# Moving the input loads of a two-layer convolution block from SyncE's queue to ScalarE's

## The diff under test

SyncE's `period` issues stores alone. ScalarE gets `loads`, which waits until the place is finished and issues its four loads in a row. It is called after the evictions of the unit in which the place's last eviction stands in either table, and for the image's last place after its last eviction and before `cross`.

```diff
-LOADS_AT = (1, 1, 0, 2)
@@ sync
-                waiting = []
                 for e in range(EVICTS):
-                    pc = e // 4
-                    if e % 4 == 3 and (more if pc < MID else after):
-                        sp.wait_ge(mm_done, n * EVICTS + (e + 1))
-                        if pc == MID:
-                            sp.wait_ge(scales_ready, (n + 1) * 4 + 2)
-                        waiting += [(g, AT[k], 1 if pc < MID else 2) for g, k in sorted(LOADS[pc], key=lambda i: AT[i[1]])]
-                    for _ in range(LOADS_AT[e % 4]):
-                        if waiting:
-                            g, q, later = waiting.pop(0)
-                            load(g, q, n + later, wrap + later)
                     store(e // 2, e % 2)
-                for g, q, later in waiting:
-                    load(g, q, n + later, wrap + later)
@@ scalar
+            def loads(n, wrap, pc):
+                later = 1 if pc < MID else 2
+                act.wait_ge(mm_done, n * EVICTS + (4 * pc + 4))
+                for g, k in sorted(LOADS[pc], key=lambda item: AT[item[1]]):
+                    act.dma_start(xs[:, slot(g, AT[k], wrap + later), :], x[n + later, g, AT[k]]).then_inc(x_in[g][AT[k]], 16)
@@ scalar, period
                         if earlier:
                             empty(n - 1, wrap - 1, EVICTS - 1)
+                            if prepares:
+                                loads(n - 1, wrap - 1, POS - 1)
                         if products:
                             cross(n)
 ...
                     for e in OUT_ACT.get(i, ()) if products else ():
                         empty(n, wrap, e)
+                    for e in OUT_ACT.get(i, []) + OUT_DVE.get(i, []) if products else ():
+                        if e % 4 == 3 and (e < 4 * MID or after):
+                            loads(n, wrap, e // 4)
```

More of the change, by code:

```diff
@@ L233, in param, with period @@
                 sp.dma_start(dst, src).then_inc(params_in, 16)
-            def period(n, wrap, more, after):
+            def period(n):
                 def store(s, m):
@@ L269, in _ @@
                 load(g, q, 1, 1)
-            period(0, 0, True, True)
+            period(0)
             with sp.Fori(0, LOOPS) as turn:
                 for c in range(1, UNROLL + 1):
-                    period(sp.snap(turn * UNROLL + c), c, True, True)
+                    period(sp.snap(turn * UNROLL + c))
             for n in range(LOOPS * UNROLL + 1, BATCH):
-                period(n, n % UNROLL, n + 1 < BATCH, n + 2 < BATCH)
+                period(n)
             for m in range(2):
```

## The program it belongs to

```python
def reference(x, ...):
    # _gn: group norm with 32 groups over channels and pixels of one image
    x = x + L0(_gn(x))   # channels 0-63: Haar transform, a depthwise 3x3, 1x3 or 3x1 filter on one band each,
                         # inverse Haar; channels 64-255 pass; then silu(y * scale + shift)
    x = x + L1(_gn(x))   # W = softplus(P) * mask + 1e-3 * eye;  einsum('oi,bihw->bohw', W, x)
    return x
```

## The kernel as it stood

| | before |
|---|---|
| median of 3 runs | 2312.09 us |
| profiled execution, own time | 2306.29 us |
| its span in the trace | 2304.5 us |
| TensorE busy | 1913.4 us (83%) |
| VectorE busy | 1907.7 us (83%) |
| ScalarE busy | 1671.6 us (73%) |
| GpSimd busy | 1377.6 us (60%) |
| HBM read and written | 269.34 MB and 268.44 MB |
| DMA queue of loads and stores | 64.8% of 16 engines' span |

### Its profile

The page is one execution under the profiler, slowest core; times in us unless marked ns, Lnnn a source line. Parts: engine busy times, 40 slices in busy tenths (PEclk is TensorE's granted clock), DMA queues, the critical chain, the costliest instruction groups (busy, mean ns, idle before and its releaser), DMA issues.

```text
span 2304.5 us, 35074 instructions
## 1 busy us (share of the span) xinstructions
PE 1913.4 (83%) x8608; PEld 855.1 (37%) x8608; DVE 1907.7 (83%) x4329; ACT 1671.6 (73%) x2368; POOL 1377.6 (60%) x1574
## 2 busy tenths in 40 slices
PE   0009989898998979889898988989798998989899
PEld 0004434343443434334343433434343443434354
DVE  6878988988889888988899898889888898898600
ACT  1767778777877758778687877868687887868733
POOL 4866667584765647566675856667485666748100
PEclk9999999999998989999999999999999999989999
DMA  7305767676775757777676766767677776767334
GB/s 307 146 0 204 288 221 274 224 274 224 264 286 209 266 201 253 259 256 272 212 284 229 276 236 248 267 214 285 222 260 252 256 279 217 275 225 274 137 146 155
DMA packets 214176, 540.28 MB, mean 234 GB/s; under 512 B 16448, under 2 KB 17344, under 8 KB 213952
## 3 DMA queue, kind: packets, MB, share of 16 engines
q1 hardware_dynamic: 213952, 537.84, 64.8%
HBM read 269.34 MB, written 268.44 MB: 233 GB/s over the span
## 4 chain that ended last, share of the span: by engine, by line
DVE 33%; PE 30%; issue 13%; DMA 11%; ACT 5%; DVEq 3%; POOLq 2%; SPq 2%; POOL 1%; ACTq 0%
PE mm L315 30%; DVE bnst L569 11%; DMA xs<-in_x 10%; DVE xs L639 7%; DVE stage L647 3%; ACT silu L384 3%; DVE sm L531 2%; DVE cpad L580 2%; DVEq L607 2%; POOLq L450 2%; DVE st L608 1%; DVE silu L534 1%; ACT junk L358 1%; SPq L239 1%; POOL lv L451 1%
## 5 line engine op out<-in xcount | busy, mean ns | idle before, releaser
L315 PE MATMUL mm<-xs,lhs 64*128 64x512 f32 x8192 | 1866.0, 611 | 42.2 <-ACT stage L350 20.8
L315 PEld LDWEIGHTS mm<-xs,lhs 64*128 64x128 f32 x8192 | 810.3, 193 | 1026.0 <-issue 894.4
L639 DVE SCALAR_TENSOR_TENSOR xs<-xs,silu 128x1024 f32<-128x1024 f32 x512 | 614.3, 1211 | 89.3 <-ACT silu L384 69.7
L569 DVE BATCH_NORM_STATS2 bnst<-xs 128x6 f32<-128x512 f32 x1024 | 634.1, 680 | 57.7 <-DMA xs<-in_x 56.4
L454 POOL TENSOR_TENSOR u<-u,lv 128x512 f32<-128x512 f32 x512 | 650.7, 1271 | 42.7
L384 ACT ACTIVATE silu<-xs,pas_b,pas_s 128x1024 f32<-128x1024 f32 x384 | 456.2, 1199 | 231.3 <-DVE pas_b L632 165.6
L350 ACT ACTIVATE stage<-mm,bias 128x1024 f32<-128x1024 f32 x347 | 381.7, 1105 | 285.6 <-PE mm L315 256.6
L358 ACT ACTIVATE junk<-xs 128x1024 bf16<-128x1024 f32 x512 | 537.7, 1050 | 59.6 <-DVE xs L639 48.4
L451 POOL TENSOR_SCALAR lv<-cpad,cn 128x512 f32<-128x512 f32 x512 | 354.5, 692 | 89.9 <-issue 89.9
L485 POOL TENSOR_SCALAR lv<-xs,cn 128x512 f32<-128x512 f32 x128 | 89.4, 699 | 379.8 <-DMA xs<-in_x 225.5
L381 ACT ACTIVATE silu<-u,acts 128x256 f32<-128x256 f32 x512 | 258.6, 555 | 35.3 <-DVE xs L639 29.5
(11 more groups left out here) (63 smaller groups left out, 347.0 us busy)
## 6 DMA issues: line engine op xcount, KB each, us to landing
xs<-in_x SPq DMA_DIRECT2D x512, 512.0 KB, 5.1
out_x<-stage SPq DMA_DIRECT2D x512, 512.0 KB, 3.5
stage<-in_P_t SPq DMA_DIRECT2D x1, 256.0 KB, 6.3
stage<-in_mask_t SPq DMA_DIRECT2D x1, 256.0 KB, 6.6
stage<-in_eye_t SPq DMA_DIRECT2D x1, 256.0 KB, 6.8
cn<-in_params SPq DMA_DIRECT2D x1, 111.0 KB, 6.1
```

Source lines behind the costliest of these rows:

```text
L315: last = pe.matmul(mm[m][:, bank * HALF:(bank + 1) * HALF], lhs[lanes, g, out_columns(g, m)], xs[lanes, slot(g, q, wrap), h * HALF:(h + 1) ...
L569: last = dve.bn_stats(bnst[:, g % 2, 2 * q + h, :], chunk_of(g, q, wrap)[:, h * HALF:(h + 1) * HALF])
L639: dve.scalar_tensor_tensor(out=x1, in0=x1, scalar=1.0, in1=silu[:, (i % 2) * CHUNK:(i % 2 + 1) * CHUNK], op0=ALU.mult, op1=ALU.add, accum_ ...
```

## Forecast, written ahead of the run

The prediction saw no saturated engine, only order as the bound: VectorE's statistics, their loads, evictions and the weights at the image's start. It summed 2312 + 21 (weights) + 15 (silus) - 20 (stores, third loads) = 2328 us, range 2285 to 2385.

## Timing with the edit

New time over old: 1.1126, so slower.

The changed kernel takes 2572.31 us (median of 4 runs, 2565.49 to 2579.34) against 2311.35 us of the kernel before (median of 4, one run more than above, 2306.15 to 2319.34): a ratio of 1.1126, 95% interval 1.1074 to 1.1178. It is slower by 261 us, about 16 us per image.

What follows compares the result with a forecast made beforehand.

Steps and rivals of the forecast that it cites:

- later weights at the image's start: Image's start: four issues between last eviction and weight scaling push it 1.9 us; TensorE's first output 1.4 us later, 21 us at most.
- four issues cost about 1.9 us: ScalarE's queue: two loads together cost the issuing engine 0.94 us, four about 1.9 us, 15 us of ScalarE per image.
- most of it falls into time when ScalarE waits anyway: ScalarE's issue time mostly falls where it now waits, since VectorE waits for it only 3.0 us per image.
- late silus cost 15 us in all: Elsewhere than the image's start, late silus on ScalarE may cost 1 us per image, 15 us.
- stores no longer stand behind loads: SyncE's queue: stores are freed of loads, but all waits for them are 50 us in the run, few decisive.
- stores and earlier third loads give back perhaps 20 us: Gain set against the costs in the sum: stores and third loads that come earlier return perhaps 20 us.
- the last load lands 10 to 11 us after the place is finished: Each place's four loads: last issued about 2.3 us earlier, but four at once need 5.8 us, so landing stays 10 to 11 us.
- the first two leave 2 us later: At a finished place, the first two loads leave about 2 us later than before.
- The way to a faster kernel that the prediction named: Third and fourth loads land 2 us earlier at three places per image, weights' delay hidden: near 2270 us; faster by over 0.5%: 0.25.

## Looking back

### Why the prediction was wrong

The prediction was 2328 us (2285 to 2385). The time was 2572.31 us against 2311.35 us before. The direction was right, but by luck in the main: the largest term that made the forecast slower, later weights at the image's start, was worth some 10 us, and the causes that count pointed nowhere or the other way in the sum. The main cause of the 261 us is what was put into ScalarE's order of work: four issues at each of eight places per image, and a wait for the finished place that holds ScalarE up above all at one of the eight. With only those waits and four tiny loads at each place added to the kernel before, it took 2440.29 us (+5.7%). The second cause is the order of loads against stores: with SyncE sending the four loads of a place at once ahead of its store, and nothing else changed, it took 2404.64 us (+4.2%). Both together, on one queue, took 2488.32 us (+7.8%).

- The prediction held that four issues cost about 1.9 us, 15 us of ScalarE per image, that most of it falls into time when ScalarE waits anyway, and that late silus cost 15 us in all. The duration was right (1.97 us for four, median). That idle time would absorb it was wrong: the issues alone, without a wait for the place, took the kernel to 2364.72 us, 58 us above the kernel before on that chip (+2.4%). ScalarE was idle 633 us in the span before, but that does not tell whether it was idle at the eight points where the issues stand, ahead of a silu that VectorE soon needs. In the kernel with those issues VectorE's additions waited 119.8 us for the plain silus, before 69.7 us. That this wait was short before (3.0 us in the image that the prediction looked at) says how seldom VectorE waited, and not how late a silu may come.
- The sum had no term for the wait for the finished place. This is the step that failed. Before, SyncE waited for it and had nothing else to do but stores of later evictions. ScalarE has silus behind it. At six of the eight places ScalarE has evicted the place's last product or a later one itself, so the wait is met when it comes. At the fifth and sixth place the last eviction is VectorE's. At the sixth ScalarE comes only a little early; at the fifth it comes well ahead and stands: 6.0 us in the mean in the changed kernel, and a silu waited up to 8.7 us for "issue", where the longest such wait before was 1.2 us. With the wait added to the issues the time went from +2.4% to +5.7%, 70 to 77 us, and the idle time ahead of the silu behind this one place went from 14.6 to 96.5 us.
- The prediction said that stores no longer stand behind loads, and that stores and earlier third loads give back perhaps 20 us. Wrong in sign and size. Evictions waited 50 us for stores before and 182 us after. A store issued 1.04 us after the first of four loads landed in 8.08 us, where the median of all is 3.5 us; the 90 stores issued within 4 us after three loads landed in 8.3 us (median), and with such a burst on one queue, ahead of the stores, they took 7.8 us. Moving the loads to a queue of their own did not keep the DMA engines free: loads and stores held them for about the same time, 64.8% of 2304.5 us (1493 us) in one queue and 58.4% of 2576.7 us (1505 us) in two. The Trainium skill ("DMA: Bandwidth & Descriptors", section "Issuing engines are not separate DMA queues") says that DMAs of whichever engine run on the same 16 DMA engines and interleave, and a second issuer saves only the sequencer's time. The trace agrees, and here that sequencer time was moved to an engine that could not spare it. With two staging buffers a late store stops the second eviction after it, and then TensorE (waits for evictions 29.8 us before, 179.9 us after). With only a quarter of each store's bytes written, the changed kernel took 2445.82 us and the kernel before 2258.04 us, one run each: about 73 us of the 261 us go with those bytes.
- The prediction said that the last load lands 10 to 11 us after the place is finished, as before, and that the first two leave 2 us later. The landing was about right: 11.1 us in the median over all places, before 12.1 us. But the late first loads were taken as harmless. They left about 4 us after the place was finished at two places of each image (4.3 and 3.8 us, median; 0.2 us before), and VectorE's statistics waited 56.4 us for loads before and 117.4 us after.
- The prediction said that the weights at the image's start come 1.9 us later, 21 us at most in the run. This happens, smaller than said: the scaling of the weights began 1.56 us late in one image, and TensorE waited 10.4 us in all for it, before 0.9 us.

The way to a faster kernel that the prediction named, with 2270 us, rested on third and fourth loads that land earlier. The last landing did come 1 us earlier, and nothing was gained.

The deeper fault is the adding of small independent terms. The two sequences of one dependence (place finished, loads, statistics; eviction, store, next eviction) meet in TensorE: a late store delays the place, and ScalarE stands longer for it. With the burst added to ScalarE's waits and issues, still on one queue, the stand at the fifth place grew from 4.8 to 7.6 us in the mean. The times do not pile up for that: the two halves cost 7.8% together, less than 5.7% and 4.2% added, as part of the waits fall together.

What is left open: the two halves on one queue cost 182 us, and the remaining 79 us of the 261 are not settled. The trace shows statistics that wait 117.4 us for loads where the two halves on one queue have 28.8 us, which points to loads that ScalarE issues late; the sharing of the DMA engines by two queues may have its part, as with loads spaced on ScalarE's queue (2583.58 us) evictions still waited 180 us for stores. Loads one eviction later on a single queue would have told these apart, but with that schedule the kernel comes to a deadlock, and there is no time for it. Also untried is the change with the fifth place's loads behind ScalarE's own next eviction, where its wait would be met. TensorE's own busy time is open too: it grew from 1913.4 to 1991.9 us for the same matmuls, beside a lower granted clock, and no run takes that apart from the waits that came with it.

### What to carry to other kernels

Before moving a DMA issue to another engine, look at the wait that it brings along, place by place: ask whether the engine has itself just done what the wait is for. Where it has not, it stands still with all that is behind (here mostly at one place of eight, and the wait cost 3.3%), and its idle share over the whole span says nothing about that point. The second queue gave no bandwidth here; what a deliberate order in one queue gave a store, ahead of the third and fourth load, was lost when the loads went out together or from elsewhere. When stores free a staging ring of two, price a late store as a stall of the matmuls.

### What the runs showed of the hardware

- A store of 512 KB landed 2.7 to 7.6 us after its issue in the kernel before and 2.7 to 10.7 us with loads on a second queue; the median stayed 3.5 us. The median hides what the burst does: stores issued within 4 us after at least three loads of 512 KB landed in 8.3 us with the loads on the other queue and in 7.8 us with them on the same queue, the rest in 3.1 us in both kernels.
- Four issues in a row took ScalarE's sequencer 1.97 us (median) with loads of 512 KB and 1.93 us with tiny ones of 256 bytes: the time is that of the issue, not of the bytes. They run while ScalarE finishes the instruction before them, and the next instruction began 1.26 to 1.77 us after the engine fell idle, at three places read in the changed kernel's trace.
- The mean granted clock of TensorE was 0.967 in the kernel before with quarter stores (busy 85% of the span), 0.959 in the kernel before (83%), 0.954 with the burst on one queue (81%), 0.944 with ScalarE's waits and tiny issues (80%), 0.93 in the changed kernel (77%). It does not follow the busy share alone: with the issues and no wait it was 0.944 at 82%, and with both halves on one queue 0.946 at 79%. The levels are 1.2 and 2.4 GHz. Matmuls of the same shape took 611 ns in the mean before and 627 ns after, 2.6% more, where the clock was 3.0% lower.
